# A graph layer's bias rows written ahead of a branch, and the sparse body of the last experts placed first on TensorE and ScalarE

## The chip, the cores and the metric

The kernel runs as one program on one core of a Trainium2 chip. The metric is the device time of one execution in microseconds. Three runs of the kernel before took 2512.04, 2518.59 and 2523.43 us; the median is 2518.59 us.

## What is computed

A model of four layers over 256 nodes with 768 features. Each layer is a graph part and a feed-forward part, each behind a layer norm and added to x. The part of the reference that the change touches is the end of layer 2's feed-forward part (eight experts, two per node), layer 3's graph part with its bias `b`, and layer 3's feed-forward part (eight experts, one per node):

```python
    x = x + _L2_ffn_ref(_layernorm(x, axis=-1)[None], L2_ffn_W1, L2_ffn_b1, L2_ffn_W2, L2_ffn_b2, ...)[0]
    x = x + _L3_gnn_ref(_layernorm(x, axis=-1), edge_index, L3_gnn_W, L3_gnn_b)
    x = x + _L3_ffn_ref(_layernorm(x, axis=-1)[None], L3_ffn_router_w, L3_ffn_wi, L3_ffn_wo)[0]
```

`_L3_gnn_ref` multiplies the nodes by W, sums the normalised messages of the neighbours and returns `out + b`. `_L3_ffn_ref` picks the one expert with the highest probability for each node, computes `relu(x @ Wi) @ Wo` and scales it with that probability.

## The kernel before

Every weight comes from HBM in units of 2304 KB. SyncE issues one DMA per unit into one of six slots (four in `ring`, two in `late`), and waits for a slot to be used before it fills it again. The other engines run their own instruction streams and meet at semaphores.

**The experts of layer 2.** `experts2` computes them in a packed form: five passes of 128 places each. `combine_half` (L1198 on TensorE) adds up an expert's result in banks 6 and 7 of PSUM, for the second half of the last pass in banks 2 and 3; VectorE adds each half to x (L2176) and raises the semaphore `out_taken`, twice a pass, ten times in all. Where an expert has more nodes than places, the rest is computed again by `rest2`, a long body that is skipped with these inputs. The skip is `overflow`: every engine waits for the semaphore `most_ready`, reads a number from the tile `over` into a register (L354) and branches on it (L355). VectorE then raises `out_taken` once more (L2231), which makes eleven.

**Layer 3's graph part.** TensorE waits for `out_taken` to be eleven, then `bias_N` writes the bias row into banks 4 to 7 (L666, four matmuls of one row of weights by 384 columns, each two MATMUL instructions in the profile, since the data is float32). Meanwhile VectorE does the layer norm of x (L1781 to L1794) and raises `ln_xn`. TensorE waits for that, sums the neighbours (L1365, 24 instructions of 256 columns), ScalarE copies the sums (L1743), and TensorE multiplies them by W on top of the bias (L659, 48 instructions).

**Layer 3's experts.** TensorE routes, gathers the nodes of each expert (L1385), and then `either` picks one of two bodies on each of TensorE, ScalarE and VectorE: `dense`, which computes every expert for every node, and `sparse3`, which gives each expert 64 places. It does so by two conditions one after the other. With these inputs `dense` is skipped and `sparse3` runs. It works on pairs of experts: `up` (L1403, 24 instructions), ScalarE's relu (L1755), `turn` (L1410), VectorE's copy (L2258), `down` (L1419), and `scatter` (L1432) into banks 4 to 7. VectorE at last adds the banks to x (L2264) and lets SyncE store the result (L491).

Of the kernel before, what the change touches and what calls it, by code (L numbers as in the profile page):

```python
# [34 lines left out]
NH = N // P  # L35
D = 768
KD = D // P
HD = D // 2
# [9 lines left out]
E3, FT3 = 8, 3  # L48
CAP3 = P // 2
# [28 lines left out]
U_E3 = U_L3G + 1  # L78
# [39 lines left out]
PASSES = ((2, 7), (1,), (3, 6), (0,), (4, 5))  # L118
# [67 lines left out]
def build(nc, weights, small, edges, xin, qT, rows8, row1, out):  # L186
    ctx = ExitStack()
    with ctx:
        sems = {}

        def sem(name):
            if name not in sems:
                sems[name] = ctx.enter_context(nc.semaphore(name))
            return sems[name]

        def sb(name, shape, dt=F32):
            return ctx.enter_context(nc.sbuf_tensor(name, shape, dt))

        ps = ctx.enter_context(nc.psum_tensor("ps", [P, 8, 512], F32))
# [17 lines left out]
        ones = sb("ones", [P, P])  # L217
        sm = sb("sm", [P, SMALL_W])
        b2r = sb("b2r", [E2, D])
        rw1 = sb("rw1", [1, D + E2])  # L220
# [131 lines left out]
        def overflow(eng, body):  # L352
            eng.wait_ge(sem("most_ready"), 1)
            most = eng.value_load(over[0:1, 0:1], min_val=0, max_val=2 * N)  # L354
            with eng.If(most > CAP2):  # L355
                body()
# [11 lines left out]
        p3f = view(qflat, 0, NH, E3 * CAP3)  # L368


        def either(eng, sparse, dense):
            eng.wait_ge(sem("most_ready"), 2)
            most = eng.value_load(over[0:1, 1:2], min_val=0, max_val=N)
            with eng.If(most > CAP3):
                dense()
            with eng.If(most <= CAP3):
                sparse()


        xsel = view(scratch, 0, KD, E1 * SLOTS)  # L380
# [250 lines left out]
        def _(pe):  # L631
            mm = nc.tensor.matmul
# [27 lines left out]
                                      start=k == 0 and not begun, stop=k == KD - 1, skip_group_check=begun)  # L660
                return last

            def bias_N(bias):
                for h in range(NH):
                    for j in range(2):
                        mm(ps[:, 4 + 2 * h + j, 0:HD], ones[0:1, :], bias[:, j * HD:(j + 1) * HD],  # L666
                           start=True, stop=False, skip_group_check=True)

            def layernorm_T(n):
                for h in range(NH):  # L670
# [316 lines left out]
            for k in range(KD):  # L987
                if k >= 2:
                    pe.wait_ge(sem("xsel_odd" if k % 2 else "xsel_even"), k // 2)
                for h in range(NH):  # L990
                    last = mm(ps[:, 2 + k % 2, :], xn[:, h, k * P:(k + 1) * P], p1[:, h, :],
                              start=h == 0, stop=h == NH - 1)
# [157 lines left out]
            def dispatch2(onehot, before):  # L1150
                width = onehot.shape[2] // 2
                for k in range(KD):
                    for c in range(2):
                        if k:
                            pe.wait_ge(sem(("xsel2_a", "xsel2_v")[c]), before + k)
                        for h in range(NH):
                            last = mm(ps[:, c, 0:width], xn[:, h, k * P:(k + 1) * P],
                                      onehot[:, h, c * width:(c + 1) * width], start=h == 0, stop=h == NH - 1)
                        last.then_inc(sem("xsel2_done"), 1)
                pe.wait_ge(sem("xsel2_a"), before + KD)  # L1160
                pe.wait_ge(sem("xsel2_v"), before + KD)

            def combine2(i, weight, y):
                for c in range(2):
                    pe.wait_ge(sem("y2_ready"), i * 2 + (c + 1))
                    for h in range(NH):
                        last = mm(ps[:, 4 + 2 * h + c, 0:HD], weight[:, h * P:(h + 1) * P],
                                  y[:, c * HD:(c + 1) * HD], start=False, stop=True, skip_group_check=True)
                last.then_inc(sem("combined2"), 1)
# [112 lines left out]
            def alone(i):  # L1282
                for U in range(UPE2):
                    twin_up(i, U, U % 2)
                    if U < 2:
                        combine_half(i - 2 + U, 0)
                    if U:
                        twin_down(i, U - 1, 1)
                    if U < 2:
                        combine_half(i - 2 + U, 1)  # L1290
                    if U == 2:
                        turned_weights(i)
                    twin_turn(i, U, U % 2)
                    twin_down(i, U, 0)
                twin_down(i, UPE2 - 1, 1)

            def experts2():
                pe.wait_ge(sem("w2T_ready"), 1)
                pe.wait_ge(sem("onehots_ready"), 2)
                dispatch2(p2, 0)  # L1300
                for group in TOGETHER:
                    if len(group) == 2:
                        together(group[0])
                    else:
                        alone(group[0])
                for c in range(2):
                    combine_half(len(PASSES) - 1, c)

            def rest2():
                done, ups, mids = len(PASSES), UPS2, FT2 * sum(LONE)  # L1310
                pe.wait_ge(sem("w2T_ready"), 2)
                bias2()
                pe.wait_ge(sem("onehots_ready"), 3)
                dispatch2(pvf, KD)

                def expert(i, first):
                    def down(F):
                        U, ft = F // 3, F % 3
                        pe.wait_ge(sem("mid2"), i * FT2 + (mids + F + 1))
                        for c in range(2):  # L1320
                            b = (ft * 12 + KD) * P + c * HD
                            last = mm(ps[:, 2 + c, 0:HD], midv[F % 2], slot_tile(OVW)[:, b:b + HD],
                                      start=F == 0, stop=F == FT2 - 1)
                            if F == FT2 - 1 and c == 0:
                                last.then_inc(sem("y2_first"), 1)
                        if ft == 2:
                            last.then_inc(sem("ovw_used"), 1)

                    for F in range(FT2):
                        U, ft = F // 3, F % 3  # L1330
                        down_first = F == 1 or F and ft == 0
                        if down_first:
                            down(F - 1)
                        if ft == 0:
                            pe.wait_ge(sem("ovw_full"), i * (16 * UPE2) + 16 * (U + 1))
                        if F == 1:
                            pe.wait_ge(sem("pwe2_ready"), i + (done + 1))
                        for k in range(KD):
                            b = (ft * 12 + k) * P
                            last = mm(ps[:, F % 2, 0:CAP2], slot_tile(OVW)[:, b:b + P],  # L1340
                                      xselv[:, k, bass.ds(i * CAP2, CAP2)], start=k == 0, stop=k == KD - 1)
                        last.then_inc(sem("up2"), 1)
                        if F == 0:
                            if not first:
                                combine2(i + (done - 1), pwev, yv)
                            turn2(i + done, pe_inv)
                        elif not down_first:
                            down(F - 1)
                    down(FT2 - 1)

                expert(0, True)
                with pe.Fori(1, E2) as i:
                    expert(i, False)
                combine2(E2 + done - 1, pwev, yv)

            experts2()
            overflow(pe, rest2)


            pe.wait_ge(sem("out_taken"), 2 * len(PASSES) + 1)  # L1360
            bias_N(rw1[:, 0:D])
            pe.wait_ge(sem("ln_xn"), NH * 7)
            for k in range(KD):
                for h in range(NH):
                    last = mm(feat(0)[:, k, :], xn[:, h, k * P:(k + 1) * P], gcn[:, h, :],  # L1365
                              start=h == 0, stop=h == NH - 1)
# [14 lines left out]
            for k in range(KD):  # L1381
                if k >= 2:
                    pe.wait_ge(sem("xsel_odd" if k % 2 else "xsel_even"), KD // 2 + k // 2)
                for h in range(NH):
                    last = mm(ps[:, k % 2, :], xn[:, h, k * P:(k + 1) * P], p3f[:, h, :],  # L1385
                              start=h == 0, stop=h == NH - 1)
# [387 lines left out]
        def _(v):  # L1774
# [89 lines left out]
            for r in range(2):  # L1864
# [9 lines left out]
                for c in range(CH):  # L1874
                    if c >= 2:
                        v.wait_ge(sem("gate_fold"), CH * r + c - 1)
                    for u in range(GROUP):
                        g = c * GROUP + u
                        h, e = pair(u)
# [201 lines left out]
            def dense(tag, u0, experts, unroll, upe):  # L2081
                v.sem_inc(sem(f"{tag}_yfree"), 1)
                with v.Fori(0, experts // unroll) as i:
                    for q in range(unroll):
                        slot, turn = place(u0 + (q + 1) * upe - 1)
                        v.wait_ge(sem(f"slot{slot}_used"), i * (unroll * upe // RING) + (turn + 1))
                        for h in range(NH):
                            last = stt(halves(x, h), nat(h), rt[:, 5, h, bass.ds(i * unroll + q, 1)], halves(x, h),
                                       ALU.mult, ALU.add)
                        last.then_inc(sem(f"{tag}_yfree"), 1)  # L2090
                        v.wait_ge(sem(f"{tag}_yfree"), i * unroll + (q + 2))
# [158 lines left out]
            def sparse3():  # L2250
# [14 lines left out]
                last.then_inc(sem("e3_yfree"), 1)  # L2265
                v.wait_ge(sem("e3_yfree"), 1)

            either(v, sparse3, lambda: dense("e3", U_E3, E3, E3, 1))
            nc.vector.memset(rsm[:, :, :], 0.0).then_inc(sem("result"), 1)


# [92 lines left out]
```

## Time and profile before

| | us |
|---|---|
| Median of three runs | 2518.59 |
| The profiled execution, whole | 2518.53 |
| Its span from the first to the last instruction | 2516.9 |
| TensorE busy | 1987.6 |
| DMA moved | 686.51 MB |

The profiled execution's own time lies 0.06 us from the median, so what is read off it needs no scaling. Times in rows count from the start of the span. In the names of engines, PE is TensorE's matmul, PEld its weight load, PEldq the sequencer of TensorE (its branches, register loads and waits), and DVEq, ACTq and SPq the sequencers of VectorE, ScalarE and SyncE.

### The profile page before, as it was taken

The page shows a single profiled execution, that of the slowest core. Times are in us where ns is not written, and L with a number is a line of the kernel's source. Part 1 is how long each engine was busy: PE and PEld are TensorE (multiplying, and loading weights), DVE is VectorE, ACT ScalarE, POOL GpSimd, SP SyncE. Part 2 cuts the span into 40 slices and gives each one's busy share as a digit, 9 for nine tenths or more (in the row PEclk, how much of TensorE's full clock was granted, in tenths as well). Part 3 has the DMA queues.
Part 4 walks back from the last instruction along what each step waited for, and adds up shares of the span by engine and source line. Part 5 has one row for each costly group of instructions (what it writes and reads, how often), then busy time and mean ns, then how long its engine had stood idle before and what let it go on. Part 6 is the DMA issues. An engine that isn't in the chain of part 4 may idle for free.

```text
span 2516.9 us, 33329 instructions
## 1 busy us (share of the span) xinstructions
PE 1987.6 (79%) x14566; PEld 1060.9 (42%) x14568; DVE 536.2 (21%) x905; ACT 522.3 (21%) x978; POOL 261.4 (10%) x373
## 2 busy tenths in 40 slices
PE   9999999999768665656777776656557799999777
PEld 5753377334564222223334432222226555554343
DVE  6027710575264000000000000000015300001111
ACT  0159810885240000000000000000014111111110
POOL 1227700573000000000000000000000000000000
PEclk9999999999779878788889897787777899999979
DMA  5530023000503999999999999999960599899932
GB/s 195 138 113 1 1 95 111 21 1 1 225 1 121 429 429 429 429 429 430 428 428 428 428 428 428 428 428 428 430 268 1 224 381 410 331 405 390 394 135 89
DMA packets 80334, 686.51 MB, mean 273 GB/s; under 512 B 42953, under 2 KB 42953, under 8 KB 43346
## 3 DMA queue, kind: packets, MB, share of 16 engines
q1 hardware_dynamic: 80210, 684.67, 65.6%
q8 instruction: 101, 1.65, 0.3%
q14 instruction: 23, 0.19, 0.0%
HBM read 683.86 MB, written 0.79 MB: 272 GB/s over the span
## 4 chain that ended last, share of the span: by engine, by line
PE 51%; DMA 30%; ACT 10%; DVE 6%; issue 2%; SPq 1%; POOL 0%; DVEq 0%; ACTq 0%; POOLq 0%
DMA ring<-in_weights 28%; PE ps L647 8%; ACT ps L1541 5%; PE ps L1020 4%; PE ps L1236 3%; PE ps L1254 3%; PE ps L1031 3%; PE ps L1219 3%; PE ps L1208 3%; DMA late<-in_weights 3%; PE ps L786 3%; PE ps L960 2%; ACT late L1516 2%; PE ps L800 1%; PE ps L766 1%
## 5 line engine op out<-in xcount | busy, mean ns | idle before, releaser
L1020 PE MATMUL ps<-ring,scratch 128*32 128x256 f32 x3096 | 252.8, 475 | 170.9 <-DMA ring<-in_weights 170.9
L1883 DVE TENSOR_TENSOR scratch<-ps,qTs 128x1024 f32<-128x1024 f32 x192 | 231.2, 1223 | 204.2 <-ACT ps L1541 202.2
L1020 PEld LDWEIGHTS ps<-ring,scratch 128*32 128x32 f32 x3096 | 109.4, 132 | 313.4 <-DMA ring<-in_weights 217.7
L2013 DVE TENSOR_TENSOR scratch<-scratch,ps 128x128 f32<-128x128 f32 x96 | 27.7, 288 | 915.6 <-ACT scratch L1641 915.6
L1541 ACT ACTIVATE ps<-ps,bgr 128x1024 f32<-128x1024 f32 x192 | 204.9, 1084 | 30.3 <-PE ps L786 28.8
L786 PE MATMUL ps<-late 64*128 64x512 f32 x768 | 199.4, 624 | 10.8 <-DVE scratch L1883 9.7
L1641 ACT ACTIVATE scratch<-ps 128x128 f32<-128x128 f32 x96 | 26.6, 278 | 766.0 <-PE ps L1020 766.0
L1031 PE MATMUL ps<-ring,scratch 128*32 128x384 f32 x1032 | 163.4, 646 | 23.5 <-ACT scratch L1643 23.5
L1020 PE MATMUL ps<-late,scratch 128*32 128x256 f32 x1512 | 111.9, 440 | 67.8 <-DMA late<-in_weights 67.8
L562 POOL TENSOR_TENSOR scratch<-scratch 128x512 f32<-128x512 f32 x96 | 121.8, 1269 | 300.7 <-DVE scratch L1883 294.4
L542 POOL TENSOR_TENSOR late<-late,mask 32x256 f32<-32x256 f32 x192 | 113.7, 608 | 61.2 <-ACT late L1488 53.1
L786 PEld LDWEIGHTS ps<-late 64*128 64x128 f32 x768 | 62.8, 185 | 109.4 <-DVE scratch L1883 68.3
L584 POOL COPY scratch<-scratch 128x192 f32 (+1 forms) x16 | 5.6, 348 | 980.2 <-DVE scratch L2020 933.4
L800 PE MATMUL ps<-scratch,stack 128*32 128x256 f32 x1152 | 101.5, 387 | 4.5 <-DVE scratch L1883 2.9
L1236 PE MATMUL ps<-ring,scratch 128*32 128x384 f32 x732 | 99.3, 495 | 6.9 <-DMA ring<-in_weights 4.7
L1254 PE MATMUL ps<-ring,scratch 128*32 128x384 f32 x732 | 102.1, 489 | 3.0 <-ACT scratch L1700 3.0
L1020 PEld LDWEIGHTS ps<-late,scratch 128*32 128x32 f32 x1512 | 49.8, 124 | 127.0 <-DMA late<-in_weights 85.9
L1031 PE MATMUL ps<-late,scratch 128*32 128x384 f32 x504 | 89.5, 593 | 11.7 <-ACT scratch L1643 11.7
L647 PE MATMUL ps<-scratch,ring 128*128 128x256 f32 x432 | 93.8, 379 | 1.4 <-ACT scratch L1504 1.4
L1025 PE MATMUL ps<-ident,scratch 128*128 128x128 f32 x96 | 36.9, 385 | 68.8 <-DVE scratch L2013 68.8
L647 PEld LDWEIGHTS ps<-scratch,ring 128*128 128x128 f32 x432 | 81.9, 190 | 13.2 <-ACT scratch L1504 2.2
L2188 DVE COPY scratch<-ps 128x384 f32<-128x384 f32 x24 | 13.4, 558 | 304.0 <-PE ps L1236 304.0
(337 smaller groups left out, 2448.3 us busy)
## 6 DMA issues: line engine op xcount, KB each, us to landing
ring<-in_weights SPq DMA_DIRECT2D x197, 2304.0 KB, 21.2
late<-in_weights SPq DMA_DIRECT2D x91, 2304.0 KB, 21.6
qTs<-in_qT SPq DMA_DIRECT2D x32, 96.0 KB, 3.0
x<-in_x SPq DMA_DIRECT2D x1, 768.0 KB, 4.6
out<-x SPq DMA_DIRECT2D x1, 768.0 KB, 3.6
sm<-in_small SPq DMA_DIRECT2D x1, 347.0 KB, 5.1
bgr<-in_small SPq DMA_DIRECT2D x16, 0.8 KB
scratch<-in_edges SPq DMA_DIRECT2D x1, 51.0 KB, 1.9
```

The source lines that it names most:

```text
L542: g.tensor_tensor(g_rows(k, h, 1 - q % 2, pr)[:, 2 * ap:2 * ap + 2, :, :], q_nat[pr, 2 * h + ap, fs].rearrange("p (j n) -> p j n", n=NB) . ...
L562: g.tensor_tensor(prod(c)[:, bs, 0:4, :], prod(c)[:, bs, 0:4, :], prod(c)[:, bs, 12:16, :], ALU.add).then_inc(sem("gate_add"), 1)
L647: last = mm(feat(bank)[:, n, :], w[:, k * D + n * P:k * D + (n + 1) * P], act[:, k, :], start=start and k == 0 and n % 2 == 0, stop=stop a ...
L786: last = mm(ps[:, pair_banks(g) + t, :], g_in[rows, k % 2, h, e, f], sel[rows, e, :, :], start=True, stop=True)
L800: last = mm(ps[t * NB:(t + 1) * NB, 2, (c % 2) * N:(c % 2 + 1) * N], stack[:, :], prod(c)[:, :, i, :], start=4 <= i < 8, stop=i < 4, skip_ ...
L1020: last = mm(ps[32 * j:32 * j + 32, 0, 0:2 * P], xe[par][:, 3 * part + kk, :], unit(u)[:, b:b + 2 * P], start=part == 0 and kk == 0, stop=p ...
L1031: last = mm(ps[32 * j:32 * j + 32, 2 + c, 0:HD], e_hT[:, 32 * j:32 * j + 32], unit(u)[:, b:b + HD], start=gi == 0, stop=gi == GROUPS - 1)
L1208: last = mm(ps[:, 1, 0:P], unit(u)[:, b:b + P], xsel2[:, k, BLOCK[i]:BLOCK[i] + P], start=k == 0, stop=k == KD - 1)
L1236: last = mm(ps[32 * j:32 * j + 32, bank, 0:3 * P], xsel2[:, k, c:c + 32], w[:, :, k, :], start=k == 0, stop=k == KD - 1)
L1254: last = mm(ps[32 * j:32 * j + 32, 4 + c, 0:HD], h2T[:, f, 32 * j:32 * j + 32], unit(owner(i, U, j))[:, b:b + HD], start=U == 0 and f == 0 ...
L1541: A(ps[:, b:b + 2, :], ps[:, b:b + 2, :], ACT.Sigmoid, bias=bgr[:, c % 4, c // 4:c // 4 + 1]).then_inc(sem("gate_sig"), 1)
L1883: tt(prod(c)[:, bs, :, :], ps[:, b:b + 2, :].rearrange("p a (i n) -> p a i n", n=NB), q_re[:, c % 4, c // 4, :].rearrange("p (b i) -> p b ...
```

## The change

It has two parts. On TensorE `bias_N` now writes one half of the nodes at a time, and both halves are written right behind the last pass and ahead of `overflow`: the first (banks 4 and 5) with no wait, the second (banks 6 and 7) once `out_taken` is nine. Inside `rest2`, which uses the same banks, they are written again at its end. And `either` has a new argument: the sparse body now stands first in the code of TensorE and ScalarE, with the dense body and its condition behind it; VectorE asks for the old order.

```diff
-        def either(eng, sparse, dense):
+        def either(eng, sparse, dense, dense_first=False):
             eng.wait_ge(sem("most_ready"), 2)
             most = eng.value_load(over[0:1, 1:2], min_val=0, max_val=N)
-            with eng.If(most > CAP3):
-                dense()
+            if dense_first:
+                with eng.If(most > CAP3):
+                    dense()
             with eng.If(most <= CAP3):
                 sparse()
+            if not dense_first:
+                with eng.If(most > CAP3):
+                    dense()
...
-            def bias_N(bias):
-                for h in range(NH):
-                    for j in range(2):
-                        mm(ps[:, 4 + 2 * h + j, 0:HD], ones[0:1, :], bias[:, j * HD:(j + 1) * HD],
-                           start=True, stop=False, skip_group_check=True)
+            def bias_N(bias, h):
+                for j in range(2):
+                    mm(ps[:, 4 + 2 * h + j, 0:HD], ones[0:1, :], bias[:, j * HD:(j + 1) * HD],
+                       start=True, stop=False, skip_group_check=True)
...
                 combine2(E2 + done - 1, pwev, yv)
+                pe.wait_ge(sem("out_taken"), 2 * len(PASSES) + 1)
+                for h in range(NH):
+                    bias_N(rw1[:, 0:D], h)
 
             experts2()
+            for h in range(NH):
+                if h:
+                    pe.wait_ge(sem("out_taken"), 2 * len(PASSES) + -1)
+                bias_N(rw1[:, 0:D], h)
             overflow(pe, rest2)
 
 
-            pe.wait_ge(sem("out_taken"), 2 * len(PASSES) + 1)
-            bias_N(rw1[:, 0:D])
             pe.wait_ge(sem("ln_xn"), NH * 7)
...
-            either(v, sparse3, lambda: dense("e3", U_E3, E3, E3, 1))
+            either(v, sparse3, lambda: dense("e3", U_E3, E3, E3, 1), dense_first=True)
```

TensorE between the experts of layer 2 and the sum over neighbours, before (a row stands for the program's own matmuls; the body of `rest2` is left out):

```order
L1198 MATMUL ps<-scratch 128x384 [waits y2_ready]
L1198 MATMUL ps<-scratch 128x384
L354 TENSOR_LOAD over [waits most_ready]
L354 ISA x2
L355 COMPARE_AND_BRANCH
...
L355 UNCONDITIONAL_BRANCH
L666 MATMUL ps<-rw1,ones 128x384 [waits out_taken]
L666 MATMUL ps<-rw1,ones 128x384 x3
L1365 MATMUL ps<-gcn,xn 128x256 [waits ln_xn]
```

The same place after:

```order
L1201 MATMUL ps<-scratch 128x384 [waits y2_ready]
L1201 MATMUL ps<-scratch 128x384
L669 MATMUL ps<-rw1,ones 128x384 x2
L669 MATMUL ps<-rw1,ones 128x384 [waits out_taken]
L669 MATMUL ps<-rw1,ones 128x384
L354 TENSOR_LOAD over [waits most_ready]
L354 ISA x2
L355 COMPARE_AND_BRANCH
...
L355 UNCONDITIONAL_BRANCH
L1373 MATMUL ps<-gcn,xn 128x256 [waits ln_xn]
```

The bias matmuls moved from behind the branch to ahead of it, and with them the wait for `out_taken`. TensorE at `either`, before:

```order
L1385 MATMUL ps<-qTs,xn 128x512 [waits xsel_odd]
L1385 MATMUL ps<-qTs,xn 128x512
L373 TENSOR_LOAD over [waits most_ready,xsel_odd,xsel_even]
L373 ISA x2
L374 COMPARE_AND_BRANCH
L1079 UNCONDITIONAL_BRANCH
L1102 MATMUL ps<-xT,late 128x256 [waits slot5_full]
...
L374 UNCONDITIONAL_BRANCH
L376 COMPARE_AND_BRANCH
L1403 MATMUL ps<-late,scratch 64x384 [waits slot0_full,slot5_full]
```

TensorE there and at the end of the program, after:

```order
L373 TENSOR_LOAD over [waits most_ready,xsel_odd,xsel_even]
L373 ISA x2
L377 COMPARE_AND_BRANCH
L1411 MATMUL ps<-late,scratch 64x384 [waits slot0_full,slot5_full]
...
L1440 MATMUL ps<-scratch 128x384 [waits y3_v,y3_a]
L1440 MATMUL ps<-scratch 128x384 x3
L377 UNCONDITIONAL_BRANCH
L380 COMPARE_AND_BRANCH
L1082 UNCONDITIONAL_BRANCH
L1105 MATMUL ps<-xT,late 128x256 [waits slot5_full]
```

The sparse body moved ahead of the dense one, right behind the first branch; the branch that skips the dense body now stands at the program's end.

## Rows read from the trace of the kernel before

**Rows 1.** The page: the chain that ended last, shares of the span by engine.
```profile
PE 51%; DMA 30%; ACT 10%; DVE 6%; issue 2%; SPq 1%; POOL 0%; DVEq 0%; ACTq 0%; POOLq 0%
```

**Rows 2.** Chain that ended last, from the last pass: start us, us, what.
```profile
2381.05 2.79 PE ps L1198 x8
...
2386.00 3.02 issue
2389.03 5.48 PE ps L666 x8
2394.51 7.39 PE ps L1365 x24
```

**Rows 3.** Lines L354 and L355, sequencers: duration ns min/median/max, first and last start.
```profile
L354 PEldq TENSOR_LOAD <-over x1: 491/491/491, 2381.8 to 2381.8; - x1
...
L355 PEldq COMPARE_BRANCH  x1: 6346/6346/6346, 2382.6 to 2382.6; - x1
L355 DVEq COMPARE_BRANCH  x1: 67/67/67, 2385.8 to 2385.8; - x1
```

**Rows 4.** Timeline of VectorE, 2380 to 2391 us: start, us, engine, line, operation.
```profile
2381.14 0.56 DVE L2182 COPY scratch<-ps 128x384 f32<-128x384 f32 x1 [1.40 <-PE ps L1254]
2382.64 0.96 DVE L2176 TENSOR_TENSOR x<-ps,x 128x768 f32<-128x768 f32 x1 [0.94 <-PE ps L1198]
...
2388.89 1.27 DVE L1794 TENSOR_SCALAR xn<-x,mv,rs 128x768 f32<-128x768 f32 x2
```

**Rows 5.** Windows: PE, PEld, DVE, ACT, POOL busy (count), granted clock, DMA share, GB/s.
```profile
2382.60:2389.00 6.40, 1.22 (x4) 0.38 (x2) 4.41 (x10) 0.30 (x1) 0.00 (x0) 0.94 0.99 420
2389.00:2394.40 5.40, 5.38 (x8) 2.49 (x8) 1.17 (x2) 0.00 (x0) 0.00 (x0) 0.50 1.02 433
2394.40:2398.50 4.10, 4.10 (x11) 3.26 (x11) 0.00 (x0) 0.00 (x0) 0.00 (x0) 0.50 1.01 432
2398.50:2402.00 3.50, 3.38 (x16) 2.64 (x14) 0.00 (x0) 0.08 (x1) 0.00 (x0) 1.00 1.00 421
2402.00:2403.40 1.40, 0.00 (x0) 0.00 (x0) 0.00 (x0) 1.37 (x1) 0.00 (x0) 1.00 0.98 421
...
2456.40:2460.10 3.70, 0.00 (x0) 0.00 (x0) 0.49 (x2) 0.00 (x0) 0.00 (x0) 0.98 0.02 4
2460.30:2463.40 3.10, 3.03 (x10) 1.38 (x12) 0.00 (x0) 0.00 (x0) 0.00 (x0) 0.51 0.02 5
```

**Rows 6.** Chain that ended last, at the two bodies: start us, us, what.
```profile
2454.88 5.49 issue
2460.37 5.55 PE ps L1403 x24
...
2466.95 4.02 PE ps L1403 x24
...
2472.18 4.11 PE ps L1419 x24
...
2495.47 3.89 PE ps L1403 x24
```

**Rows 7.** Lines L374 and L376, sequencers of the three engines, columns as in rows 3.
```profile
L374 ACTq COMPARE_BRANCH  x1: 45/45/45, 2453.8 to 2453.8; - x1
...
L374 PEldq COMPARE_BRANCH  x1: 3681/3681/3681, 2456.4 to 2456.4; - x1
...
L376 PEldq COMPARE_BRANCH  x1: 76/76/76, 2460.1 to 2460.1; - x1
```

**Rows 8.** DMA issues of 2470 to 2500 us: KB each, median us from issue to landing.
```profile
late<-in_weights SPq DMA_DIRECT2D x1, 2304.0 KB, 8.9
ring<-in_weights SPq DMA_DIRECT2D x1, 2304.0 KB, 14.2
```

**Rows 9.** The end: TensorE's last drain and final barrier, line L188 (columns as in rows 3).
```profile
L188 PEldq DRAIN  x1: 2833/2833/2833, 2507.9 to 2507.9; - x1
...
L188 PEldq EVENT_SEMAPHORE  x1: 51/51/51, 2516.9 to 2516.9; - x1
```

## The prediction

> **What bounds the kernel now.** I read the chain that ended last first. By engine it is TensorE for 51% and DMA for 30% [rows 1]; the DMA share lies in the experts of layers 1 and 2, which the change leaves alone. So only the last 140 us matter, and there I read the chain in order of time. Two stretches in it are "issue", in which TensorE waits for nothing that the chain names: 3.02 us ahead of the bias rows [rows 2] and 5.49 us ahead of the sparse body [rows 6]. The rows of the branch lines tell what they are. TensorE's sequencer spends 6.346 us on the branch that skips `rest2` [rows 3] and 3.681 us on the one that skips the dense body [rows 7], while the same branches take VectorE 0.067 us and ScalarE 0.045 us [rows 3, 7]. A branch that TensorE falls through takes 0.076 us [rows 7]. The DMA engines are at 0.99 during the first skip and at 0.02 during the second [rows 5], so the short price is that of idle queues and the long one that under weight traffic. That is my reading of two rows, not a proof.
>
> By the Trainium skill, page "Runtime: NRT & Kernel Launch", section "Instruction fetch mechanics", prefetch is sequential and a taken branch whose target is outside the fetched window must wait for a DMA; the long rows agree. The page "Advanced Engine Details and Errata", section "Control Flow Timing", gives about 108 ns for a compare-and-branch. By that price part 2 below would gain nothing and part 1 would be limited by the layer norm, 4.2 us, for 2514.3; the measured 6.346 and 3.681 us decide here.
>
> **Part 1, the bias rows.** Before, in order: the last pass ends at 2381.05 + 2.79 = 2383.84. The skip began at 2382.6 under it, and ends at 2388.97. Then come eight bias instructions in 5.48 us, and L1365 follows at 2394.51 [rows 2, 3]; its first instruction starts in the gap of pipelining at 2394.4 [rows 5]. The layer norm that L1365 also waits for is done at 2388.89 + 1.27 = 2390.16 [rows 4].
>
> After: the bias rows have the shape of L1198's instructions in columns (128x384), which take 2.79 / 8 = 0.35 us each at full clock [rows 2]. Eight take 2.8 us and end at 2386.6. The first half waits for nothing. The second waits for `out_taken` at nine, which VectorE raises at 2382.64 + 0.96 = 2383.60 [rows 4], before TensorE has got through the first half (2383.84 + 1.4 = 2385.2). So on the arrays nothing waits. In the sequencer it does: the register load began at 2381.8, right behind the wait for VectorE's copy, which ended at 2381.14 + 0.56 = 2381.70 [rows 3, 4]. Now it stands behind the wait for 2383.60, 1.90 us later. The load and the branch are queued behind that wait, and L1365 behind the branch. The branch starts at 2382.6 + 1.9 = 2384.5 and, at 6.35 us, ends at 2390.9. The bias rows (until 2386.6) and the layer norm (2390.2) both lie under it. L1365 starts at 2390.95 in place of 2394.45: **3.5 us less**. That the 5.48 us of bias give only 3.5 is due to the 1.9 us by which the skip begins later. If the skip costs only 3.68 us, the layer norm ends last and the gain is 4.2 us. If it takes 2 us more than 6.35, 1.5 us. If the cover of the bias rows were gone, they would cost their 2.8 us.
>
> The clock: before, it was at half (1.2 GHz) for the bias rows and for 4.1 us of L1365, then full, with 16 instructions in 3.38 us, 0.21 us each [rows 5]. The one-row bias matmuls at half clock did not bring it back; the wide ones did. After, TensorE's wide work pauses from 2383.8 to 2390.9, which is 7 us against 10.6 before. I take the same half-clock start of L1365, and 7.39 us for it as before. Were all 24 at half clock, at 0.42 us each, it would take 10.1, 2.7 more; were none, 5.0, 2.4 less.
>
> **Part 2, the order of the bodies.** On TensorE the 3.681 us branch is replaced by one that is fallen through, 0.076 us, and the second condition ahead of the body (0.076 us) is gone as well. The body starts 3.7 us earlier, at 2456.6 in place of 2460.34. The `pw3` one-hots that VectorE makes are wanted only behind the first 24 instructions. The pause of TensorE shrinks from 5.49 to 1.7 us. Behind the long pause the clock was at 0.51 [rows 5] and the first 24 instructions took 5.55 us, against 4.02 for the next 24 [rows 6]. Behind a pause of 1.4 us, that of 2402.0 to 2403.4, it stayed at 1.00 [rows 5]; 1.7 is close to that, so I take the full clock, 1.5 us less. Sum: **5.2 us less**, between 3.7 and 5.2.
>
> On ScalarE the skip takes 0.045 us either way; nothing. VectorE keeps its order. The branch that skips the dense body moves behind the sparse one on TensorE: its drain begins at 2507.9, and the final barrier is passed at 2516.9 [rows 9]. A skip of 3.7 us, or even of 6.35, ends under the final addition and the store. It costs nothing up to 9 us. The last two units are issued once the first `down` is through (2472.18 + 4.11 = 2476.3), and land 14.2 us after issue, at about 2490.8; `up` wants them at 2495.47 [rows 6, 8]. Both shift together, so they don't end up late.
>
> **The sum.** 3.5 + 5.2 = 8.7 us. From the profiled execution's 2518.53 that gives 2509.8; the median of 2518.59 stands 0.06 above it, so 2509.9 us.
>
> **The rivals.**
> 1. *The skip gets cheaper and the clock stays up.* The skip starts 1.9 us later and might find its fetch served sooner; L1365 then starts at 2390.2 (4.2 us) and runs at full clock (2.4 more). With part 2 that is 11.8 us: 2506.8. For it: the wide work pauses 3.5 us less. Against it: DMA is at 1.02 and 1.01 right behind the old skip [rows 5], so the queues are as full. 12%.
> 2. *The clock takes it back.* L1365 all at half clock (+2.7), the sparse body still starts at half (+1.5): 8.7 - 4.2 = 4.5 us, 2514.1. For it: the start of that body comes 1.7 us after the last wide matmul, a little more than the pause shown. 13%.
> 3. *The reordering does not do what it says*: TensorE stalls on the code behind the branch also when it falls through, so part 2 gives nothing and 3.5 us remain: 2515.1. For it: code after a branch was never shown running straight into a long body. Against: 0.076 us for the branch it fell through. 7%.
> 4. *Slower than before: the skip of `rest2` becomes the long wait.* It starts 1.9 us later and nothing but it stands ahead of L1365. Each microsecond that it takes beyond 6.35 is lost. At 9.85 part 1 gives nothing; at 9.85 + 5.2 = 15 the whole change gives nothing, and at 20 us it is 5 us slower: 2523.6. For it: DMA at full load. Against: this load is in the 6.35 already. 3%.
>
> By the Trainium skill, page "Runtime: NRT & Kernel Launch", section "Instruction fetch mechanics", the skip now at the end of the program must wait for its target too. It would start at about 2499 and be through at 2503 to 2506, before the store; so the rule changes no number.
>
> **How the numbers follow.** The forecast, 2509.9, holds 65%. Its own terms span 1.5 + 3.7 = 5.2 to 4.2 + 2.4 + 5.2 = 11.8 us, or 2513.4 to 2506.8. Rivals 2 and 3 reach to 2515.1. The three runs before span 2512.0 to 2523.4, and a new median may stand 2 to 3 us off for that alone; with it the range is 2504 to 2517. A measurement of this kernel tells about 0.5%, or 12.6 us, from no change: below 2506.0 counts as faster. Rival 1 gives half of its 12%, and the spread of the forecast adds some 12%: 0.18 faster. Slower is rival 4, 0.03. The rest, 0.79, is within 0.5%.
>
> **What would show it.** In the profile after: the bias rows follow the last pass with no gap, at 0.35 us each; TensorE's branch on L355 starts 1.9 us later relative to the last pass and takes 5 to 7 us; L1373 starts some 7.1 us after the last pass's end (10.6 before) and takes about 7.4 us. The branch ahead of the sparse body takes under 0.1 us, TensorE pauses 1.7 us there, and the first 24 instructions take 4.0 us at a granted clock of 1.00. A branch of 3.7 us or more stands behind the last `scatter`, and ends before the store lands. I am wrong if L355 takes over 8 us, if the sparse body still starts over 3 us late or at half clock, or if the last barrier waits for TensorE.

## The result, and the profile after

The first comparison, six runs of each, gives a median of 2502.41 us for the changed kernel and 2518.84 us for the one before: a ratio of 0.994, with a 95% interval of 0.9921 to 0.9958. That is 16.4 us less where 8.7 were forecast, and outside the range of 2504 to 2517.

The profiled execution of the changed kernel took 2504.68 us with a span of 2503.0 us, 13.9 less than before. I split the span at the end of the last pass of layer 2's experts (the end of the row of L1198, now L1201), since nothing ahead of it is changed. Before, the last pass ends at 2383.84 and 133.1 us follow [rows 2]; after, it ends at 2377.21 and 125.8 us follow. So 7.3 of the 13.9 us lie where the change is, and 6.6 lie ahead of it. The two parts are taken one after the other.

Behind the last pass, the chain that ended last in the changed kernel (start us, us, what), answering to [rows 2, 6]:

```profile
2374.42 2.79 PE ps L1201 x8
...
2382.27 1.28 DVE xn L1802 x2
2383.55 0.88 issue
2384.43 8.22 PE ps L1373 x24
...
2446.03 1.80 issue
2447.83 4.09 PE ps L1411 x24
...
2452.94 4.02 PE ps L1411 x24
```

The eight bias instructions have left the chain, and the 3.02 us of "issue" ahead of them too. What is left is 0.88 us between the layer norm and the neighbour sum, now L1373: the end of the skip. Ahead of the sparse body 5.49 us have become 1.80. The lines of the branches, of the bias rows and of the final barrier (duration ns min/median/max, first and last start us), answering to [rows 3, 7, 9]:

```profile
L354 PEldq TENSOR_LOAD <-over x1: 488/488/488, 2377.0 to 2377.0; - x1
...
L355 PEldq COMPARE_BRANCH  x1: 6483/6483/6483, 2377.9 to 2377.9; - x1
...
L377 PEldq COMPARE_BRANCH  x1: 88/88/88, 2447.6 to 2447.6; - x1
...
L380 PEldq COMPARE_BRANCH  x1: 3725/3725/3725, 2493.9 to 2493.9; - x1
...
L188 PEldq DRAIN  x1: 61/61/61, 2497.7 to 2497.7; - x1
...
L188 PEldq EVENT_SEMAPHORE  x1: 51/51/51, 2502.9 to 2502.9; - x1
...
L669 PE MATMUL ps<-rw,ones x8: 481/481/585, 2377.1 to 2379.5; 1*128 1x384 f32 x8
```

The skip of `rest2` still costs 6.483 us and now begins 0.7 us after the last pass, where it began 1.2 us before its end: 1.9 us later, as worked out. The bias rows follow the last pass without a gap. The branch ahead of the sparse body takes 0.088 us, and the long branch, 3.725 us, has moved to the end, where TensorE is through at 2497.7 and waits 5.2 us for the others.

The clock in windows (PE, PEld, DVE, ACT, POOL busy with counts, granted clock, DMA share, GB/s), answering to [rows 5]:

```profile
2377.20:2380.10 2.90, 2.80 (x8) 1.32 (x8) 1.61 (x3) 0.00 (x0) 0.00 (x0) 0.95 1.05 451
...
2384.40:2390.00 5.60, 5.57 (x13) 4.49 (x14) 0.00 (x0) 0.00 (x0) 0.00 (x0) 0.50 0.99 421
2390.00:2392.70 2.70, 2.64 (x12) 1.95 (x11) 0.00 (x0) 0.03 (x1) 0.00 (x0) 0.99 1.02 437
2446.00:2447.80 1.80, 0.03 (x1) 0.01 (x1) 1.45 (x3) 0.00 (x0) 0.00 (x0) 1.00 0.00 0
2447.80:2452.90 5.10, 5.07 (x34) 2.84 (x34) 0.24 (x1) 0.49 (x1) 0.00 (x0) 1.00 0.00 0
```

The bias rows ran at nearly full clock. The neighbour sum started at half, stayed there for 5.6 us in this execution (4.1 before) and took 8.22 us (7.39 before). The pause of 1.8 us ahead of the sparse body kept the full clock, and its first 24 instructions took 4.09 us.

Ahead of the last pass both kernels run the same instructions. One stretch that holds most of the 6.6 us is the end of layer 1's experts, between about the same two instructions in both. The kernel before, and then the changed one:

```profile
1840.00:1876.00 36.00, 21.41 (x177) 8.27 (x178) 3.09 (x14) 1.66 (x6) 0.00 (x0) 0.72 0.67 288
```

```profile
1835.50:1866.40 30.90, 18.67 (x175) 7.20 (x176) 3.00 (x13) 1.66 (x6) 0.00 (x0) 0.78 0.80 342
```

It took 36.0 and 30.9 us at a granted clock of 0.72 and 0.78. That two executions differ there is plain; whether two kernels do is what the comparisons below ask.

### The profile page after: what moved, and what is told of

Same layout as the page of the kernel before. It is cut to its first block, busy times and chain, and to the rows that moved or that the text cites. A ratio compares the mean times of both kernels' runs of the same rounds, so it can differ in the third digit from the quotient of the medians.

```text
span 2503.0 us, 33331 instructions
## 1 busy us (share of the span) xinstructions
PE 1974.1 (79%) x14568; PEld 1057.7 (42%) x14568; DVE 535.9 (21%) x905; ACT 521.4 (21%) x978; POOL 260.9 (10%) x373
## 4 chain that ended last, share of the span: by engine, by line
PE 50%; DMA 31%; ACT 10%; DVE 6%; issue 2%; SPq 1%; POOL 0%; DVEq 0%; ACTq 0%; POOLq 0%
DMA late<-in_weights 16%; DMA ring<-in_weights 15%; PE ps L651 8%; ACT ps L1549 5%; PE ps L1023 4%; PE ps L1239 4%; PE ps L1257 3%; PE ps L1034 3%; PE ps L1222 3%; PE ps L1211 3%; PE ps L789 3%; PE ps L963 2%; ACT late L1524 2%; PE ps L803 1%; PE ps L769 1%
## 5 line engine op out<-in xcount | busy, mean ns | idle before, releaser
L1023 PE MATMUL ps<-ring,scratch 128*32 128x256 f32 x3096 | 242.8, 460 | 166.9 <-DMA ring<-in_weights 166.9
L2021 DVE TENSOR_TENSOR scratch<-scratch,ps 128x128 f32<-128x128 f32 x96 | 27.6, 287 | 906.4 <-ACT scratch L1649 906.4
L1034 PE MATMUL ps<-ring,scratch 128*32 128x384 f32 x1032 | 154.4, 608 | 23.5 <-ACT scratch L1651 23.5
L1257 PE MATMUL ps<-ring,scratch 128*32 128x384 f32 x732 | 102.1, 489 | 3.0 <-ACT scratch L1708 3.0
L1239 PE MATMUL ps<-ring,scratch 128*32 128x384 f32 x732 | 101.0, 501 | 3.1 <-DMA ring<-in_weights 3.0
L2196 DVE COPY scratch<-ps 128x384 f32<-128x384 f32 x24 | 13.4, 558 | 304.5 <-PE ps L1239 304.5
```

The costliest lines, as they stand in the source:

```text
L1023: last = mm(ps[32 * j:32 * j + 32, 0, 0:2 * P], xe[par][:, 3 * part + kk, :], unit(u)[:, b:b + 2 * P], start=part == 0 and kk == 0, stop=p ...
L1034: last = mm(ps[32 * j:32 * j + 32, 2 + c, 0:HD], e_hT[:, 32 * j:32 * j + 32], unit(u)[:, b:b + HD], start=gi == 0, stop=gi == GROUPS - 1)
L1239: last = mm(ps[32 * j:32 * j + 32, bank, 0:3 * P], xsel2[:, k, c:c + 32], w[:, :, k, :], start=k == 0, stop=k == KD - 1)
L1257: last = mm(ps[32 * j:32 * j + 32, 4 + c, 0:HD], h2T[:, f, 32 * j:32 * j + 32], unit(owner(i, U, j))[:, b:b + HD], start=U == 0 and f == 0 ...
```

## The experiments

Two theories. A: the change acts only behind the last pass, some 8 to 9 us, and the rest of the 16.4 is how single executions scatter. B: the change also shortens what is ahead of it, by where the code lies. The expectations give each theory's numbers. Times with "+" count from the end of the last pass; all are read off the chain of each profile as above.

**Each part alone.** For part 1 alone, the changed kernel with the old order of the bodies:

```diff
-        def either(eng, sparse, dense, dense_first=False):
+        def either(eng, sparse, dense, dense_first=True):
```

> Part 1 alone: the bias rows ahead of the branch, the dense body first as before. Theory A (the whole effect lies behind the last pass of layer 2's experts, as the two profiles show it: 133.1 us from the end of the last pass to the end of the span before, 125.8 after): 3.5 us less by my sum, 2.6 by the two profiles (3.4 to the start of the neighbour sum, 0.8 given back in it at half clock), so a ratio of 0.9986 to 0.9990. Theory B (the change also moves the time of the stages ahead of it, which were 6.6 us shorter in the profile after, by the place that the code has in memory): this part or the other carries some 7 us more; if this one, 10 us less, ratio 0.996.

Measured: 2514.45 us against 2515.73, ratio 0.9996 (0.998 to 1.0012). The sum starts at +6.6, 4.1 us earlier than in the first profile of before. But 131.4 us remain behind the last pass, so only 1.7 us are left of it. The chain at the sparse body, which in this kernel is reached by the long branch, shows what took the rest:

```profile
2442.68 5.17 issue
2447.85 1.55 PE ps L1411 x4
2449.40 1.12 issue
2450.52 5.45 PE ps L1411 x20
```

There is a second stop, 1.12 us, four instructions into the body, and the 24 instructions end 8.1 us after they began (5.55 before). The stop is 1.1 of these 2.6 us; most of the rest is the clock, which stayed at half for the first 6.75 us of the body here and for 3.0 before [rows 5]:

```profile
2447.85:2454.60 6.75, 5.63 (x18) 1.96 (x20) 0.00 (x0) 0.00 (x0) 0.00 (x0) 0.50 0.02 5
```

None of the three profiles of the kernel before, which reaches the body by the same branch, has the stop. The Trainium skill, page "Runtime: NRT & Kernel Launch", section "Instruction fetch mechanics", has the sequencer fetch instructions in blocks one after the other. The trace agrees: two of the DMA queues carry instructions, and one of them, q8, whose packets are the ones that come under TensorE's long jumps, moves one of 16 KiB ahead of the end of the stop (window 2448.0 to 2449.4; packets, MB, share of the 16 engines):

```profile
q8 instruction: 1, 0.02, 4.3%
```

In the trace that packet starts at 2448.21 and lands at 2449.16, and the matmuls go on 1.36 us later. So the stop is a wait for instructions. That it comes after only four matmuls would be because the jump lands close to the end of a block; this is argued, and no run moved the target alone to show it.

For part 2 alone, the kernel before with the new `either`:

```diff
-            either(v, sparse3, lambda: dense("e3", U_E3, E3, E3, 1))
+            either(v, sparse3, lambda: dense("e3", U_E3, E3, E3, 1), dense_first=True)
```

> Part 2 alone: the sparse body first on TensorE and ScalarE, the bias rows behind the branch as before. Theory A: 5.1 us less, as the profile after shows (3.7 from the branch, 1.5 from the clock), ratio 0.998; TensorE pauses 1.8 us ahead of the sparse body and its first 24 instructions take 4.1 us. Theory B: if this part carries the rest, 12 us less, ratio 0.995.

Measured: 2509.08 us, ratio 0.9971 (0.9952 to 0.9989). TensorE pauses 1.77 us, the first 24 instructions take 4.09 us, and 129.3 us remain behind the last pass, against 133.1. That is 3.8 us where 5.1 were expected: from the gather on 4.7 us are saved, and the neighbour sum, which this part doesn't touch, took 8.25 us in place of 7.39. Neither ratio fits theory B, this one only just: its interval begins at 0.9952, and theory B asked for 0.995.

**The same kernels again.** Five comparisons, of the kernel before with itself and of the changed kernel with it.

> The kernel before once more, unchanged, under another name. Theory A with chance (the stages ahead of the change vary by several us from run to run, and the medians with them): a ratio of 1.000, and an interval as wide as plus or minus 0.2%. It tells how much two medians of one kernel differ. If its median is off by 5 us or more, the 6.6 us ahead of the change in the profile need no cause.

> The changed kernel once more, unchanged. Theory A: 7.3 to 8.7 us less than before, ratio 0.9965 to 0.9971. Theory B: 16 us less again, ratio 0.9935.

> The changed kernel a third time, on what chip it falls to. Theory A with chance (the stages ahead of the change vary by plus or minus 5 us from execution to execution, and the first comparison drew six low values): 7 to 9 us less than before, ratio 0.9965 to 0.9972. Theory B (the change shortens the stages ahead of it too): 14 us less or more, ratio under 0.995.

> The changed kernel and the kernel before, once more side by side. Open is why the first comparison gave 16.4 us less, where the stretch behind the last pass gives 9 and two later comparisons 6.6 and 7.1 us by their medians. Theory A with chance: 7 to 10 us less here too, the last pass ends anywhere between 2376 and 2388 us in both kernels, and 124 to 126 us remain behind it. Theory B (a real shortening ahead of the change that only some sessions show): 14 us less or more.

> The kernel before under another name, against itself: ratio 1.000 within 0.2%; 133 to 134 us between the end of the last pass and the end of the span, and the branch at L355 at 5.8 to 6.5 us. Theory A with chance: the end of the last pass falls where that of the changed kernel can fall, 2376 to 2388. Theory B: it stays later than the changed kernel's by 6 us or more.

| run | median us | before us | ratio (interval) | last pass ends | behind it |
|---|---|---|---|---|---|
| before, first | | 2518.84 | | 2383.8 | 133.1 |
| before again | 2518.15 | 2515.73 | 0.9999 (0.9981 to 1.0016) | 2387.9 | 134.0 |
| before, third | 2514.54 | 2515.17 | 0.9997 (0.998 to 1.0014) | 2378.8 | 132.0 |
| after, first | 2502.41 | 2518.84 | 0.994 (0.9921 to 0.9958) | 2377.2 | 125.8 |
| after again | 2509.17 | 2515.73 | 0.9975 (0.996 to 0.999) | 2381.4 | 123.8 |
| after, third | 2510.47 | 2517.58 | 0.9966 (0.9945 to 0.9986) | 2376.4 | 123.1 |
| after, fourth | 2505.25 | 2515.17 | 0.9967 (0.9947 to 0.9987) | 2376.6 | 123.4 |

The stretch behind the last pass takes 132 to 134 us in the three profiles of before (mean 133.0) and 123.1 to 125.8 in the four of after (mean 124.0): 9.0 us, well outside their scatter. The end of the last pass falls anywhere in 2378.8 to 2387.9 in the one and 2376.4 to 2381.4 in the other. Three later comparisons give 6.6, 7.1 and 9.9 us by their medians. All 42 runs of after have a mean of 2508.0 us and all 137 of before one of 2516.3, a difference of 8.3 us, give or take 1.9. One execution of either kernel scatters with a standard deviation of 5.1 to 5.5 us. That speaks for theory A.

The place of the last pass by itself would speak for theory B: in the ten profiles of kernels with the bias rows ahead of the branch it ends at 2375.4 to 2381.4, in the other four (before three times, part 2 alone) at 2378.8 to 2387.9. But these are one execution of each. Taking the stretch behind the last pass from the mean of all runs leaves 2383.3 us for the kernel before (137 runs) and 2383.1 us for the seven kernels with the bias rows ahead (105 runs), equal within 1.3 us, so the part ahead is not shortened by 7 us. And the stretch shown above differs between executions of the same code: from the third last L2013 to L1809 (L2021 and L1817 in the changed kernel) it takes 31.9, 30.9 and 31.0 us in the three profiles of before, but 27.3 in that of part 2 alone, and 27.3, 30.9, 27.3 and 27.3 in the four of after.

Chance explains the first comparison only poorly: of medians of six drawn from the other 36 runs of after, about 2 in 1000 are as low as 2502.41. A cause that was there in that session alone can't be excluded, and stays open.

**What the skip costs, and why.** The changed kernel, with SyncE holding back the last experts' weights until the layer norm is done:

```diff
             for u in range(U_L3G, UNITS):
+                if u == U_E3:
+                    sp.wait_ge(sem("ln_xn"), NH * 7)
                 slot, turn = place(u)
```

> The changed kernel, and SyncE waits for the layer norm (ln_xn at fourteen) before it issues the first unit of the last experts, so that no weights are in flight while TensorE skips rest2. Theory A (the skip costs 3.4 to 3.8 us, and the rest of its 5.8 to 6.5 us is its fetch waiting behind weights): the branch at L355 takes 3.3 to 3.8 us, the layer norm then ends last, and the neighbour sum starts 6.4 us after the last pass in place of 7.2; 0.8 us less than the changed kernel in that stretch, no more. The units land by about 2410 and are wanted at 2448, so nothing waits for them. Rival (the long price comes from how far the branch jumps or where its target lies): it still takes 5.8 us or more, and nothing moves.

The branch and the DMA share under it:

```profile
L355 PEldq COMPARE_BRANCH  x1: 3647/3647/3647, 2376.4 to 2376.4; - x1
```

```profile
2376.40:2380.00 3.60, 2.05 (x7) 0.88 (x5) 2.31 (x6) 0.00 (x0) 0.00 (x0) 0.85 0.02 5
```

The same jump over the same code takes 3.647 us with the DMA engines at 0.02, against 5.8 to 6.5 in the ten profiles in which weights are in flight. The instruction queue tells why. First this kernel from 2377.3 to 2378.7, then the changed kernel from 2377.9 to 2381.9 (weights alone, no instructions), and last the changed kernel from 2381.9 to 2383.0:

```profile
q8 instruction: 1, 0.02, 5.6%
```

```profile
q1 hardware_dynamic: 96, 1.71, 99.8%
```

```profile
q8 instruction: 1, 0.02, 5.7%
```

The packet starts 1.0 us into the jump here and 4.1 us into it there, takes 1.3 and 1.0 us, and the jump ends 1.4 us after it has landed in both. It is the same in all 28 long jumps of the fourteen profiles: one packet each, and the jump ends 1.4 to 1.5 us behind it. With idle queues the packet starts 1.0 us into the jump (once 1.5), with weights in flight 3.4 to 4.1. The branches that fall through have no packet. So the skip of `rest2` is dear because the fetch of its target waits for weights. The sum starts at +6.4, directly behind the layer norm. 123.5 us remain in place of 124.0. Median 2505.08, ratio 0.9963 (0.9943 to 0.9983), which can't be told from the changed kernel's.

**What the clock costs.** The changed kernel with wide matmuls, which the result doesn't need, put under the skip:

```diff
                 bias_N(rw1[:, 0:D], h)
+            for _ in range(5):
+                mm(ps[:, 0, :], ident[:, :], sm[:, 0:512], start=True, stop=True)
             overflow(pe, rest2)
```

> The changed kernel, and five matmuls of 128x512 into an unused bank behind the bias rows and ahead of the branch (work that the result doesn't need). Theory A (the neighbour sum starts at half clock because no wide matmul runs under the skip): ten instructions of 0.43 us, 4.3 us, fill the pause from +2.8 to +7.1 us after the last pass; the sum then takes 5.2 us at full clock in place of 7.0 to 8.3, 2 to 3 us less than the changed kernel between the last pass and the end. Rival (the queue to the arrays doesn't hold 36 instructions, so the branch starts later): the branch starts up to 4 us later, and the stretch is up to 1 us longer.

Measured: median 2504.75, ratio 0.9961 (0.9941 to 0.9981); the branch started hardly later relative to the last pass (+0.8, against +0.7), so the queue holds them. The sum took 5.2 us at a granted clock of 1.00. But the fill ended only at +8.9:

```profile
2378.40:2381.20 2.80, 2.80 (x9) 1.43 (x10) 1.53 (x3) 0.00 (x0) 0.00 (x0) 1.00 1.04 448
2381.20:2387.10 5.90, 5.90 (x10) 2.46 (x11) 3.08 (x8) 0.29 (x1) 0.00 (x0) 0.71 0.99 421
```

The first row is the bias rows, the second the fill, with a clock of 0.71: it fell to half just behind the 2.8 us of one-row matmuls, although TensorE never paused. What the sum won, the slow fill took: 123.7 us remain. With four such matmuls and the quiet skip it is the same:

> Both together, with four such matmuls. Theory A: the neighbour sum starts 6.4 us after the last pass at full clock and takes 5.2 us: 3 to 4 us less than the changed kernel in that stretch, 11 to 12 us less than before, ratio 0.9955. If one of the two does nothing, what the other gives alone.

Median 2504.63, ratio 0.9957 (0.9936 to 0.9979), sum at +8.1 by the chain and 5.2 us long, 123.2 us behind the last pass. The 3 to 4 us that were expected didn't come, because of the same half-clock fill. So the next kernel keeps the quiet skip and mixes wide and one-row matmuls:

```diff
+            def warm(n):
+                for _ in range(n):
+                    mm(ps[:, 0, :], ident[:, :], sm[:, 0:512], start=True, stop=True)
...
-            def bias_N(bias, h):
+            def bias_N(bias, h, between=0):
                 for j in range(2):
...
+                    if h + j < 2:
+                        warm(between)
...
-                bias_N(rw1[:, 0:D], h)
+                bias_N(rw1[:, 0:D], h, between=1)
             overflow(pe, rest2)
```

> The changed kernel with the quiet skip of e3, and three wide matmuls (not needed by the result) put between the four bias matmuls, one behind each of the first three, in place of four behind them all. In e5 the clock fell to half just behind the 2.8 us of one-row bias matmuls, in spite of the wide work that followed. Theory A (one-row matmuls don't hold the clock): mixed with wide ones, bias and fill take 8 x 0.35 + 6 x 0.43 = 5.4 us at full clock, the neighbour sum starts 6.4 us after the last pass at a granted clock of 1.00 and takes 5.3 us, so the multiplication by W starts +13.4 us after the last pass (14.8 in e5, 15.2 in e3) and the end comes at +122 us (123.2 and 123.5). Rival (the fall had another cause, such as the branch or the end of the experts): the clock is at half again in this stretch and W starts at +14.5 or later.

The windows of the bias rows with their fill, and of the sum:

```profile
2379.00:2384.50 5.50, 5.50 (x13) 1.72 (x12) 3.75 (x9) 0.29 (x1) 0.00 (x0) 1.00 0.03 6
2385.50:2390.90 5.40, 5.40 (x25) 4.44 (x24) 0.00 (x0) 0.00 (x0) 0.00 (x0) 1.00 0.84 311
```

The clock is at 1.00 throughout, W starts at +13.4 as worked out, and 119.5 us remain (2.5 us less than expected, since the scores behind it also ran partly at full clock here: 3.05 us in place of 5.30). Median 2500.24, ratio 0.9944 (0.9924 to 0.9963). Last, the same in the later pauses:

```diff
             used(U_L3G, last)
+            warm(6)
             layernorm_T(7)
             normalised(7)
             scores(xT, S("rw"), None)
+            warm(3)
             pe.wait_ge(sem("route_ready"), 2)
             positions()
+            warm(2)
```

> e6, and wide matmuls into an unused bank also in the later pauses: six behind the multiplication by W (5.1 us into a pause of 5.4), three behind the router's scores (2.6 into 3.9) and two behind the positions (1.7 into 2.2). Before and after, the clock stood at half from about 4 us behind the multiplication by W until 4 us into the gather. Theory A (the pauses cost the clock, and wide work in them holds it): transposes 1.4 us in place of 2.8, scores 2.7 in place of 5.3, gather 10.2 in place of 12.3 to 12.9: 6 us less than e6, end at +116 us after the last pass, 17 us less than before, ratio 0.9935. Rival (narrow matmuls of 8 columns let the clock fall anyway, and the fill then runs at half clock and delays): the gather still takes 12 us or more and the stretch is 2 us longer than e6 or the same.

The chain of this kernel, and of the kernel before at the same three steps (transposes, scores, gather):

```profile
2409.98 1.54 PE ps L684 x12
...
2412.62 2.85 PE ps L1124 x24
2415.47 4.37 PE ps L671 x6
...
2423.17 10.57 PE ps L1404 x24
```

```profile
2424.62 2.84 PE ps L673 x12
...
2428.55 5.30 PE ps L1113 x24
...
2442.39 12.49 PE ps L1385 x24
```

All three went as expected, though the second fill took 4.37 us in place of 2.6. 114.9 us remain behind the last pass, 18.1 less than the mean before. Median 2497.25, ratio 0.9929 (0.9907 to 0.9952): the fastest kernel here. It did not run beside the changed kernel; that it is ahead of it rests on the stretch (114.9 against 124.0) and on the means of all runs (2497.4 from six against 2508.0 from 42).

## Why the prediction was right or wrong

**What bounds the kernel: right.** Both stretches of "issue" were TensorE's branches, and both went as the branch rows said.

**The price of the skips: right, and its reading held.** 5.8 to 6.5 us under weights and 3.3 to 3.9 with idle queues, and e3 turned the one into the other, with the start of the fetch as what moved. That also settles it against the 108 ns that the Trainium skill, page "Advanced Engine Details and Errata", section "Control Flow Timing", gives for a compare-and-branch: the branches that fall through here come near it (0.076 and 0.088 us), TensorE's long jumps do not.

**Part 1: right in size.** Forecast 3.5 us to the start of the sum. It starts at +10.7, +10.1 and +10.7 in the three profiles before and at +7.2, +7.2, +6.6 and +6.7 after: means of 10.5 and 6.9, 3.6 us less. The branch began 1.9 us later, as worked out.

**The sum at half clock: right on average, not in each execution.** Forecast 7.39 us; it took 8.22 in the first profile after, which gave back 0.8 us, and about 7.0 in the three others; before, 6.8 to 8.3.

**Part 2: right.** 5.2 us forecast. From the start of the gather to the end of the span it is 74.5 us in the mean before and 69.3 after, 5.2 less.

**The tail branch: right.** It is there, 3.4 to 3.8 us long, and ends some 5 us before the last barrier.

**The rivals.** The clock did not take the gain back (rival 2; 0.8 us of it in the first profile), the fall-through did not stall (rival 3, 0.088 us), and the later skip stayed at its price (rival 4). Rival 1 did not come about: the skip stayed at its price under weights and the sum started at half clock in all four profiles.

**The range: wrong.** This is the step that failed: the term for how far a new median may stand off, put at 2 to 3 us from three runs of before, was about half of what it should have been. One execution scatters by 5.1 to 5.5 us, so a median of six has a standard error of about 1.25 x 5.3 / 2.45 = 2.7 us and may stand 5 us off at 95%, and the difference of two such medians more. The base of the sum, the median of three runs, was off as well: 2518.59 against a mean of 2516.3 over 137 runs. So of the 7.5 us between the forecast of 2509.9 and the measured 2502.41, 1.9 lie between the forecast and the mean of the changed kernel's 42 runs (2508.0), and 5.6 between that mean and the first comparison. The 8.7 us of the sum were borne out by the difference of the means (8.3, give or take 1.9; 7.6 without the first comparison) and by the stretch behind the last pass (9.0). The chance given to "faster by over 0.5%", 0.18, was too low for the same reason. That the first comparison fell so low is put down to chance only for want of another cause: theory B is excluded as a lasting effect of the change, and something that was there in that session alone stays open.

## What to carry to other kernels

A branch of TensorE that jumps far is a stall of its own, 3.3 to 3.9 us here and about 6 with weights in flight, so let the likely body fall through, put the long skip where the engine has nothing left to do, and keep queues idle where a skip ends last (in e3 that gave 0.5 us only, as the layer norm ended just ahead of the skip). Before you forecast a total to a few parts in a thousand, learn the scatter of single executions and set the range by it; judge the change by the stretch behind the last unchanged instruction, which showed 9 us cleanly where totals scattered by 20. And count what a pause costs in clock behind it: wide matmuls in TensorE's pauses gave, with the quiet skip, as much here as the whole change (124.0 to 114.9 us).

## What the runs showed that I had not expected

- In e4 and e5 the granted clock fell to half 0.5 and 1.2 us behind 2.8 us of one-row matmuls (1x128 weights), with no pause of TensorE at all. With wide ones mixed in (e6, e7) it stayed at 1.00.
- With unneeded wide matmuls in the pauses the clock was at full through the gather, though it fell to half for 3.4 us in the fill behind the scores: the gather took 10.57 us in place of 12.49, and e7 was 0.7% faster than before.
- A long jump can cost twice: a stop of 5.17 us, and then 1.12 us more four instructions into the body behind it (e1).
- The same jump takes 3.647 us with idle queues and up to 6.483 with weights in flight. The difference lies ahead of one packet of 16 KiB in the instruction queue, which starts 1.0 us into the jump in the one and 4.1 us in the other.
